# Max-plus stage of a graph and feed-forward layer: weight steps of one engine moved from its bias operand into TensorE's product, token shares changed

## The chip, the cores and the metric

The kernel runs on one core of a Trainium2 chip. The metric is the device time of one execution in microseconds (us); lower is better. Engines: TensorE (PE in the profile, its weight loads PEld), VectorE (DVE), ScalarE (ACT), GpSimd (POOL) and SyncE (SP, which here only issues DMAs).

## The reference, cut to what matters

`x` is 64 graphs x 256 nodes x 256 features, 16,384 tokens in all. The part that the change touches is `t`, a product of tokens and weights in which addition takes the place of multiplication and the maximum that of the sum, for 1,024 outputs of 256 features each.

```python
x = x + gnn(layernorm(x), adj, ...)            # two matrix products, RMS norm, SiLU
xx = layernorm(x)                              # [T = 16384, D = 256]
t = max over d of (xx[:, None, :] + Wt[None, :, :]) + bt        # [T, F = 1024]
cvx = max over p of (t * sl_cvx + of_cvx)      # 8 lines
ccv = min over p of (t * sl_ccv + of_ccv)
trop = s * cvx + (1 - s) * ccv                 # s = sigmoid(alpha)
classical = gelu(xx @ Wc + bc)
g = sigmoid(xx @ Wg + bg)
x = x + (g * trop + (1 - g) * classical) @ Wd + bd
```

## The kernel before

Five stages follow one another: weight preparation (`stage_prepare`), the graph part (`stage_gnn`), the second norm (`stage_norm`), the max-plus stage (`stage_tropical`) and the feed-forward rest (`stage_ffn`). Each begins when the one before it has ended on all engines.

The max-plus stage walks `t` as a chain over the features d. Instead of the running maximum itself it holds the maximum less the token's present term, so that a step is one addition and one maximum with 0: `chain = relu(chain + (x[d] - x[d+1]) + (w[d] - w[d+1]))`. TensorE adds the token difference: it multiplies a 0/1 matrix (`pick`, which picks one of 32 rows in each of three bfloat16 parts, so that their sum has the precision of float32) by the token differences `ax`, into a PSUM tile that it accumulates on. ScalarE then does the relu in place with the weight difference `dw` as its bias, one value a partition; a partition is one of 128 outputs.

The tokens are shared out over three engines, each with its own form of the chain:

- ScalarE: 6 blocks of 970 tokens (`A_WIDE`), 4 pairs of output tiles, 256 features, 2 tiles: 12,288 steps (line 1027). TensorE's product for one is an A pass (line 980): two matmuls, 512 and 458 columns.
- VectorE: 9 blocks of 980 tokens (`V_WIDE`), taking two features a step: 9,216 steps (line 1061). It takes the maximum of the PSUM tile, the odd token row (`row`, loaded broadcast over partitions) and a weight `cut`. Here the weight differences already come through TensorE: `vwt` has, below the 96 picking rows, three rows with the parts of the weights, against rows of ones in `vx`. That is a V pass (line 995), over 128 rows.
- GpSimd: the remaining 1,744 tokens, without TensorE, adding (line 942) and taking the maximum (line 945) on a running tile `grun`.

The order on TensorE is written out: `span` repeats A A V A V A V, 256 times in a body that loops 12 times. There are two PSUM tiles a consumer (`achain`, `vchain`, g = 0 and 1), used in turn; each pass waits until its consumer has ended on its tile (`a_relued`, `v_maxed`), and each step waits for its pass (`a_summed`, `v_summed`). SyncE issues, in one order, the row loads (a ring of eight rows, each waiting for VectorE to be done with the old one), the loads of `vwt`, `vx` and `ax`, and the stores. The weight parts that `vwt` takes lie in a scratch tensor in HBM (`wp_d`), written in `stage_prepare`.

Of the kernel before, what the change touches and what calls it, by code (L numbers as in the profile page):

```python
# [32 lines left out]
A_WIDE, V_WIDE = 970, 980  # L33
# [19 lines left out]
class Shared:  # L53


    def __init__(self, nc, ctx, io):
# [20 lines left out]

        self.wp_d = dram("wp_scratch", [PARTS, 2, FT // 2 * (D // 2) + UNIT // 2, P], BF16)
# [12 lines left out]
    def hold_weights(self, ctx):  # L91

        self.wt = ctx.enter_context(self.nc.sbuf_tensor("wt", [P, self.FT, self.D + 1], F32))
        self.dw = ctx.enter_context(self.nc.sbuf_tensor("dw", [P, self.FT, self.D], F32))
        self.cut = ctx.enter_context(self.nc.sbuf_tensor("cut", [P, self.FT, self.D // 2], F32))
# [19 lines left out]
def stage_prepare(s):  # L115
# [3 lines left out]
    with ExitStack() as ctx:  # L119
# [7 lines left out]
        C3 = 1  # L127
        dwf = sb("p_dw", [P, FT, NQ])
# [10 lines left out]
        with nc.Block() as block:  # L139
            @block.sync  # L140
            def _(sp):
# [14 lines left out]
                for m in range(PARTS):  # L156
                    for g in range(2):
                        sp.dma_start(s.wp_d[m, g, 0:FT // 2 * NQ, :].rearrange("(n p) f -> p n f", p=NQ),
                                     part[:, m, 0].rearrange("p (n g f) -> p n g f", g=2, f=P)[:, :, g])\
                            .then_inc(ws_out, 16)  # L160
                        sp.dma_start(s.wp_d[m, g, FT // 2 * NQ:], part[0:UNIT // 2, m, 0, g * P:(g + 1) * P])\
                            .then_inc(ws_out, 16)
                sp.wait_ge(ws_out, 16 * PARTS * 2 * 2)
# [25 lines left out]
            def _(dve):  # L189
# [6 lines left out]
                dve.tensor_tensor(s.dw[:], s.wt[:, :, 0:D], s.wt[:, :, 1:D + 1], ALU.subtract)\  # L196
                    .then_inc(w_done, 1)
                dve.tensor_tensor(dwf[:, :, 0:1], s.wt[:, :, 0:1], s.wt[:, :, 1:2], ALU.subtract)\
                    .then_inc(w_done, 1)
                dve.tensor_tensor(dwf[:, :, 1:NQ - 1], s.wt[:, :, 1:D - 4:2], s.wt[:, :, 3:D - 2:2],  # L200
                                  ALU.subtract).then_inc(w_done, 1)
                dve.tensor_copy(dwf[:, :, NQ - 1:NQ], s.wt[:, :, D - 3:D - 2]).then_inc(w_done, 1)
# [544 lines left out]
def stage_tropical(s):  # L747
# [25 lines left out]
    UQ = UNIT // 2  # L773
    XR = 8
# [4 lines left out]
    with ExitStack() as ctx:  # L779
# [8 lines left out]
        pick = sb("t_pick", [SEL, UNIT, P], BF16)  # L788
# [13 lines left out]
        vwt_in = [sem("t_vwt_in0"), sem("t_vwt_in1")]  # L802
# [15 lines left out]
        with nc.Block() as block:  # L818
            @block.sync
            def _(sp):  # L820
# [10 lines left out]

                def load_vwt(n):
# [4 lines left out]
                def rows(b, n, q):  # L837

                    with sp.Fori(0, UQ // XR) as i:
                        m = sp.snap(n + i * (2 * XR))  # L840
                        for r in range(XR):
                            sp.wait_ge(v_maxed, m + (2 * r + 2))
                            sp.dma_start(row[:, r], s.dx_d[ds(i * (2 * XR) + (2 * (q + r) + 1), 1), ds(v_begin(b), VW)]
                                         .rearrange("a t -> (a t)").partition_broadcast(P)).then_inc(row_in[r], 16)
# [14 lines left out]
                def unit(c, i, k):  # L859
# [6 lines left out]
                    n = sp.snap(c * (SPANS * V_SPAN) + (i * V_SPAN + k * UNIT))  # L866
                    rows(b, n, u * UQ)
                    load_vwt(Q * NU + u + 1)
                    if u == 0:
                        load_vx(b, NU - 1)  # L870
                        store_v(c * 3 + (Q - 1) // 4, (Q - 1) % 4, n)
                    else:
                        load_vx(b1, u - 1)
                    if kk == 0 and au == 0:
                        load_ax(c * 2 + R // 4, NU - 1)
                    elif kk == 0:
                        load_ax(a1, au - 1)
                    elif kk == 1:
                        load_ax(a1, au)
                    if kk == 1 and au == 0:  # L880
                        store_a(c * 2 + (R - 1) // 4, (R - 1) % 4, c * (SPANS * A_SPAN) + R * PASSES)

                sp.dma_start(pick[:], io["sel"]).then_inc(const_in, 16)
# [3 lines left out]
                sp.wait_ge(wt_pad, 2)  # L887
                load_vwt(0)
                sp.wait_ge(room_clear, 4)
                with sp.Fori(0, NC) as c:  # L890
                    for i in range(SPANS):
                        for k in range(3 * NU):

                            with sp.Fori(c, c + 1) as here:
                                unit(here, i, k)
                store_a(NA - 1, 3, NA * 4 * PASSES)
                store_v(NV - 1, 3, NV * 4 * PASSES // 2)
                for half in range(2):
                    sp.wait_ge(vwt_in[half], (NV * 4 * (NU // 2) + 1 - half) * 32)
# [8 lines left out]
            def _(pool):  # L908
                pool.memset(vx[SEL:P], 0.0).then_inc(pad_done, 1)
                pool.wait_ge(pad_done, 1)  # L910
                pool.memset(vx[SEL:ROWS], 1.0).then_inc(pad_done, 1)
                pool.wait_ge(pad_done, 2)
# [47 lines left out]
            def _(pe):  # L960
                pe.wait_ge(pick_done, 4)
                pe.wait_ge(pad_done, 2)

                def span(i):
                    na, nv = pe.snap(i * A_SPAN), pe.snap(i * V_SPAN)

                    vw = pe.snap(i * (3 * NU * 16) + 32)
# [44 lines left out]
            def _(act):  # L1012
                act.sem_inc(a_relued, 2)

                def unit(r, pair, u):
# [520 lines left out]
```

## Time and profile before

| | us |
|---|---|
| median of 3 runs | 15808.76 |
| lowest and highest | 15803.55, 15808.91 |
| the profiled execution | 15809.44 |
| its span in the profile | 15807.2 |
| max-plus stage in it | 1427 to 13365 |

| engine | busy us | share of the span |
|---|---|---|
| PE | 14121.4 | 89% |
| DVE | 14142.2 | 89% |
| ACT | 14604.6 | 92% |
| POOL | 11960.8 | 76% |

Busy time is the union of an engine's instructions. It says neither that an engine was at its peak nor which one the others wait for. In a row of a group the mean length of one instruction can be longer than busy time by count, where neighbours overlap. "[0.39 <-PE ...]" behind a row is the idle time ahead of it and what ended it.

### The profile page before, as it was taken

The page shows a single profiled execution, that of the slowest core. Times are in us where ns is not written, and L with a number is a line of the kernel's source. Part 1 is how long each engine was busy: PE and PEld are TensorE (multiplying, and loading weights), DVE is VectorE, ACT ScalarE, POOL GpSimd, SP SyncE. Part 2 cuts the span into 40 slices and gives each one's busy share as a digit, 9 for nine tenths or more (in the row PEclk, how much of TensorE's full clock was granted, in tenths as well). Part 3 has the DMA queues.
Part 4 walks back from the last instruction along what each step waited for, and adds up shares of the span by engine and source line. Part 5 has one row for each costly group of instructions (what it writes and reads, how often), then busy time and mean ns, then how long its engine had stood idle before and what let it go on. Part 6 is the DMA issues. An engine that isn't in the chain of part 4 may idle for free. (4 is left out here: it accounts for less than half of the span.)

```text
span 15807.2 us, 245409 instructions
## 1 busy us (share of the span) xinstructions
PE 14121.4 (89%) x53324; PEld 5039.8 (32%) x53324; DVE 14142.2 (89%) x12929; ACT 14604.6 (92%) x15112; POOL 11960.8 (76%) x4678
## 2 busy tenths in 40 slices
PE   8996999999989899899999999999999998898998
PEld 5663222222222222222222222222222222444444
DVE  7776999999999999999999999999999998999998
ACT  3446999999999999999999999999999999999998
POOL 2325999999999999999999999999999980000000
PEclk9997999999999999999999999999999999999999
DMA  1118777777777777777777777777777775111111
GB/s 54 46 43 301 241 250 248 251 245 244 250 247 252 242 246 251 247 247 257 248 247 244 249 250 247 247 246 249 249 248 244 247 245 187 47 48 52 47 50 43
DMA packets 1013209, 3201.02 MB, mean 203 GB/s; under 512 B 126871, under 2 KB 300631, under 8 KB 1012253
## 3 DMA queue, kind: packets, MB, share of 16 engines
q1 hardware_dynamic: 941564, 2725.82, 51.9%
q0 software_dynamic: 70784, 464.34, 7.7%
q8 instruction: 466, 7.63, 0.2%
q14 instruction: 395, 3.23, 0.1%
HBM read 3027.52 MB, written 162.19 MB: 202 GB/s over the span
## 5 line engine op out<-in xcount | busy, mean ns | idle before, releaser
L1027 ACT ACTIVATE t_achain<-t_achain,dw 128x970 f32<-128x970 f32 x12240 | 11780.1, 1061 | 133.8 <-PE t_achain L980 109.4
L1061 DVE SCALAR_TENSOR_TENSOR t_vchain<-t_row,cut,t_vchain 128x980 f32<-128x980 f32 x9144 | 10780.0, 1239 | 1071.3 <-PE t_vchain L995 1048.2
L980 PE MATMUL t_achain<-t_ax,t_pick 96*128 96x512 bf16 (+1 forms) x24576 | 7191.3, 374 | 1141.0 <-ACT t_achain L1027 1063.2
L942 POOL TENSOR_TENSOR t_grun<-t_grun,t_grow 128x1744 f32<-128x1744 f32 x2040 | 7887.9, 3867 | 6.7
L995 PE MATMUL t_vchain<-t_vx,t_vwt 128*128 128x512 bf16 (+1 forms) x18432 | 5385.2, 373 | 52.1 <-DMA t_vwt<-wp_scratch 15.5
L945 POOL TENSOR_SCALAR t_grun<-t_grun,wt 128x1744 f32<-128x1744 f32 x2040 | 3476.7, 1704 | 0.1
L980 PEld LDWEIGHTS t_achain<-t_ax,t_pick 96*128 96x128 bf16 x24576 | 1506.9, 97 | 6143.2 <-ACT t_achain L1027 6028.7
L995 PEld LDWEIGHTS t_vchain<-t_vx,t_vwt 128*128 128x128 bf16 x18432 | 1568.0, 98 | 2746.3 <-DVE t_vchain L1061 1370.3
L1248 PE MATMUL f_chain<-f_t,f_diag 128*128 128x512 f32 x1536 | 804.1, 649 | 246.2 <-ACT f_chain L1363 211.6
L1350 ACT ACTIVATE f_piece<-f_t,f_rel,coef 128x1024 f32<-128x1024 f32 x768 | 919.6, 1230 | 0.9 <-DVE f_ccv L1456 0.2
L340 POOL TENSOR_TENSOR g_sqa<-g_sq 128x512 f32<-128x512 f32 x32 | 40.6, 1268 | 671.4 <-ACT g_sq L470 671.4
L1344 ACT ACTIVATE f_piece<-f_t,f_dif 128x1024 f32<-128x1024 f32 x384 | 461.0, 1232 | 83.2 <-DVE f_cvx L1478 83.2
L1248 PEld LDWEIGHTS f_chain<-f_t,f_diag 128*128 128x128 f32 x1536 | 299.7, 203 | 646.8 <-ACT f_chain L1363 246.6
L389 PE MATMUL g_ps_h<-g_agg,g_w 128*128 128x512 f32 x1024 | 450.6, 598 | 58.2 <-ACT g_agg L453 58.2
L1231 PE MATMUL f_ps_h<-f_xT,f_wg 128*128 128x512 f32 x1024 | 484.2, 606 | 0.0
L1231 PE MATMUL f_ps_h<-f_xT,f_wc 128*128 128x512 f32 x1024 | 474.1, 596 | 0.0
L1266 PE MATMUL f_ps_o<-f_wd,f_cl 128*128 128x256 f32 x2048 | 473.9, 380 | 0.0
L409 PE MATMUL g_ps_y<-g_w,g_h 128*128 128x256 f32 x2048 | 459.5, 380 | 4.6 <-ACT g_h L481 4.6
L1266 PEld LDWEIGHTS f_ps_o<-f_wd,f_cl 128*128 128x128 f32 x2048 | 390.1, 190 | 79.0 <-issue 28.7
L409 PEld LDWEIGHTS g_ps_y<-g_w,g_h 128*128 128x128 f32 x2048 | 388.2, 191 | 70.6 <-issue 20.2
L470 ACT ACTIVATE g_sq<-g_h 128x512 f32<-128x512 f32 x256 | 161.4, 631 | 263.8 <-DVE g_h L565 216.0
L481 ACT ACTIVATE g_h<-g_h,rw 128x512 f32<-128x512 f32 x256 | 163.4, 711 | 234.0 <-DVE g_h L587 234.0
(128 smaller groups left out, 6694.4 us busy)
## 6 DMA issues: line engine op xcount, KB each, us to landing
t_row<-dx_scratch SPq DMA_DIRECT2D x4608, 490.0 KB, 4.6
t_grow<-dx_scratch POOLq DMA_DIRECT2D x256, 1744.0 KB, 10.3
f_t<-t_scratch SPq DMA_DIRECT2D x128, 512.0 KB, 3.5
t_vx<-dxs_scratch SPq DMA_DIRECT2D x885, 61.2 KB, 2.5
t_scratch<-t_vout SPq DMA_DIRECT2D x74, 490.0 KB, 4.0
t_ax<-dxs_scratch SPq DMA_DIRECT2D x597, 60.6 KB, 2.1
dxs_scratch<-n_part SPq DMA_DIRECT2D x96, 256.0 KB, 3.8
t_scratch<-t_aout SPq DMA_DIRECT2D x50, 485.0 KB, 5.4
```

What stands on the lines that cost most here:

```text
L409: mm = pe.matmul(ps_y[:, t], h[:, par, f, t * P:(t + 1) * P], w2[:, f], start=(f == 0), stop=(f == FT - 1))
L942: pool.tensor_tensor(grun[:, f], old, src, ALU.add).then_inc(g_moved, 1)
L945: pool.tensor_scalar(grun[:, g], grun[:, g], BIG, s.wt[:, half * GF + g, e + 1:e + 2], ALU.min, ALU.max)\
L980: mm = pe.matmul(achain[g][:, lo:hi], pick[:, j, :], ax[0:SEL, u, lo:hi], start=(u == 0 and j == 0), stop=True, skip_group_check=True)
L995: mm = pe.matmul(vchain[g][:, lo:hi], vwt[g][:, n % 2, q, :], vx[:, u, lo:hi], start=(u == 0 and q == 0), stop=True, skip_group_check=True)
L1027: act.activation(achain[g][:, 0:AW], achain[g][:, 0:AW], ACT.Relu, bias=step)\
L1061: ins = dve.scalar_tensor_tensor(chain, row[:, r], cut, chain, ALU.max, ALU.max)
L1231: mm = pe.matmul(ps_h[:, slot, b * BANK:(b + 1) * BANK], w[:, c, f * P:(f + 1) * P], xT[:, par, c, b * BANK:(b + 1) * BANK], start=(c == 0 ...
L1248: mm = pe.matmul(chain[:, b * BANK:(b + 1) * BANK], diag[:, f, m], t[:, f % TR, b * BANK:(b + 1) * BANK], start=False, stop=True, skip_gro ...
L1266: mm = pe.matmul(ps_o[:, q % 2, k % OT], cl[:, par, f, k * P:(k + 1) * P], wd[:, f], start=False, stop=(f == FT - 1))
L1344: act.activation(piece[:, k % AR], ti, ACT.Relu, bias=dif[:, 2 * side + 1, f, p:p + 1], scale=dif[:, 2 * side, f, p:p + 1]).then_inc(piece ...
L1350: act.activation(piece[:, k % AR], ti, ACT.Identity, bias=rel[:, side, f, p:p + 1], scale=s.coef[:, 2 * side, f, p:p + 1]).then_inc(piece_ ...
```

## The change

ScalarE's chain takes its weights the way VectorE's already did. `pick` gives way to two tiles `awt`, one for each output tile of the pair, with the 96 picking rows and below them three rows with the parts of the weight differences; `ax` gets rows of ones below its 96 (two more memsets on GpSimd), and the A pass contracts over all 128 rows. ScalarE's step is a relu without a bias. The weight differences of all features are cut in three parts in `stage_prepare` and written to a new scratch tensor `ws_d`, and SyncE loads them in halves of 16 features while the other half is in use; TensorE waits for them (`awt_in`). SyncE's row loads are written out by halves of a unit for that. The shares become 6 x 976, 9 x 992 and 1,600 tokens. The number of passes and steps stays.

```diff
-A_WIDE, V_WIDE = 970, 980
+A_WIDE, V_WIDE = 976, 992
...
+        self.ws_d = dram("ws_scratch", [PARTS, 2, FT // 2 * D + UNIT, P], BF16)
...
+        C3 = DH + 1
...
+                        for c in range(DH):
+                            sp.dma_start(s.ws_d[m, g, 0:FT // 2 * D, :].rearrange("(n p) f -> p n f", p=D)
+                                         [c * P:(c + 1) * P], part[:, m, c].rearrange("p (n g f) -> p n g f", g=2, f=P)
+                                         [:, :, g]).then_inc(ws_out, 16)
...
-        pick = sb("t_pick", [SEL, UNIT, P], BF16)
+        awt = [sb(f"t_awt{g}", [P, UNIT, P], BF16) for g in range(2)]
...
+                def load_awt(n, half):
+
+                    at = (n // NU % (FT // 2)) * D + n % NU * UNIT + half * HA
+                    for g in range(2):
+                        sp.dma_start(awt[g][SEL:ROWS, half * HA:(half + 1) * HA, :], s.ws_d[:, g, at:at + HA, :])\
+                            .then_inc(awt_in[half], 16)
...
-                    rows(b, n, u * UQ)
-                    load_vwt(Q * NU + u + 1)
...
+                    rows(b, n, u * UQ + half * XR)
+                    if half == 0:
+                        load_vwt(Q * NU + u + 1)
+                        if kk == 0:
+                            load_awt(R * NU + au, 1)
+                        elif kk == 1:
+                            load_awt(R * NU + au + 1, 0)
...
                     elif kk == 1:
+                        load_awt(R * NU + au + 1, 1)
                         load_ax(a1, au)
...
+                    elif kk == 2:
+                        load_awt(R * NU + au + 2, 0)
...
+                        if j % HA == 0 and g == 0:
+                            pe.wait_ge(awt_in[j // HA], aw + n * 32)
                         pe.wait_ge(a_relued, na + (p + 1))
...
-                            mm = pe.matmul(achain[g][:, lo:hi], pick[:, j, :], ax[0:SEL, u, lo:hi],
+                            mm = pe.matmul(achain[g][:, lo:hi], awt[g][:, j, :], ax[:, u, lo:hi],
...
-                                act.activation(achain[g][:, 0:AW], achain[g][:, 0:AW], ACT.Relu, bias=step)\
-                                    .then_inc(a_relued, 1)
...
+                                act.activation(achain[g][:, 0:AW], achain[g][:, 0:AW], ACT.Relu).then_inc(a_relued, 1)
```

How the instructions stand. ScalarE, the first steps of the max-plus stage, before:

```order
L1033 ISA
L1027 ISA [waits t_a_summed]
L1027 ACTIVATE t_achain<-t_achain,dw 128x970
L1021 REGISTER_ALU
L1027 ISA [waits t_a_summed]
L1027 ACTIVATE t_achain<-t_achain,dw 128x970
```

and of the changed kernel:

```order
L1056 ISA
L1053 ACTIVATE t_achain<-t_achain 128x976 [waits t_a_summed]
L1048 REGISTER_ALU
L1053 ACTIVATE t_achain<-t_achain 128x976 [waits t_a_summed]
L1048 REGISTER_ALU
```

The instruction that set the bias's address, and carried the wait for TensorE, is gone; the wait stands on the step itself.

TensorE, the first passes of the stage, before:

```order
L977 ISA [waits t_ax_in0]
L980 MATMUL t_achain<-t_ax,t_pick 128x512 [waits t_a_relued]
L980 MATMUL t_achain<-t_ax,t_pick 128x458
L977 REGISTER_ALU
L980 MATMUL t_achain<-t_ax,t_pick 128x512 [waits t_a_relued]
```

and of the changed kernel:

```order
L1004 ISA [waits t_ax_in0]
L1005 ISA [waits t_awt_in0]
L1008 MATMUL t_achain<-t_ax,t_awt 128x512 [waits t_a_relued]
L1008 MATMUL t_achain<-t_ax,t_awt 128x464
L1005 REGISTER_ALU
L1008 MATMUL t_achain<-t_ax,t_awt 128x512 [waits t_a_relued]
```

The wait for the new weights comes in ahead of a pass, here and after each 32 A passes; later ones stand on the register step that is already there.

SyncE, behind the eight row loads of a unit (the last of them, then what follows), before:

```order
L843 DMA t_row<-dx_scratch 128x980
L839 REGISTER_ALU
L839 COMPARE_AND_BRANCH
L835 DMA t_vwt<-wp_scratch 3x2048 x2
L828 ISA
L828 DMA t_vx<-dxs_scratch 32x980
```

and of the changed kernel:

```order
L855 DMA t_row<-dx_scratch 128x992
L848 DMA t_vwt<-wp_scratch 3x2048 x2
L842 DMA t_awt<-ws_scratch 3x2048 x2
L834 ISA
L834 DMA t_vx<-dxs_scratch 32x992
```

The loop over the rows is written out, and two loads of ScalarE's weights come in ahead of the loads of the token differences.

## Rows read from the trace of the kernel before

**Rows 1.** page, part 5: count | busy us, mean ns | idle before, releaser

```profile
L1027 ACT ACTIVATE t_achain<-t_achain,dw 128x970 f32<-128x970 f32 x12240 | 11780.1, 1061 | 133.8 <-PE t_achain L980 109.4
L1061 DVE SCALAR_TENSOR_TENSOR t_vchain<-t_row,cut,t_vchain 128x980 f32<-128x980 f32 x9144 | 10780.0, 1239 | 1071.3 <-PE t_vchain L995 1048.2
```

**Rows 2.** windows: the whole max-plus stage, busy us and instructions of each engine

```profile
1427.00:13365.00 11938.00, 10771.16 (x43008) 3074.75 (x43006) 10861.33 (x9215) 11826.37 (x12288) 11513.75 (x4356) 0.99 0.73 247
```

**Rows 3.** waits, 5000 to 9000 us: us in total, times, longest us

```profile
DVE t_vchain L1061 <- PE t_vchain L995: 353.3, 1034, 7.5
```

**Rows 4.** timeline of one round: start us, duration us, engine line op, tiles

```profile
13356.85 0.58 PE L980 MATMUL t_achain<-t_ax,t_pick 96*128 96x512 bf16 x2
13357.80 0.59 PE L980 MATMUL t_achain<-t_ax,t_pick 96*128 96x512 bf16 x2 [0.38 <-ACT t_achain L1027]
13358.23 0.58 PE L995 MATMUL t_vchain<-t_vx,t_vwt 128*128 128x512 bf16 x2
13358.76 0.59 PE L980 MATMUL t_achain<-t_ax,t_pick 96*128 96x512 bf16 x2
13359.19 0.58 PE L995 MATMUL t_vchain<-t_vx,t_vwt 128*128 128x512 bf16 x2
13359.72 0.58 PE L980 MATMUL t_achain<-t_ax,t_pick 96*128 96x512 bf16 x2
13360.25 0.59 PE L995 MATMUL t_vchain<-t_vx,t_vwt 128*128 128x512 bf16 x2
13360.68 0.58 PE L980 MATMUL t_achain<-t_ax,t_pick 96*128 96x512 bf16 x2
```

**Rows 5.** timeline of one engine: unbroken runs of ScalarE and of VectorE

```profile
13279.86 82.69 ACT L1027 ACTIVATE t_achain<-t_achain,dw 128x970 f32<-128x970 f32 x86
...
4983.38 3.53 DVE L1061 SCALAR_TENSOR_TENSOR t_vchain<-t_row,cut,t_vchain 128x980 f32<-128x980 f32 x3 [0.24 <-PE t_vchain L995]
```

**Rows 6.** timeline, norm and GNN stages: ScalarE instructions without a bias

```profile
1186.16 1.02 ACT L707 ACTIVATE n_dxT<-n_ps 128x1024 f32<-128x1024 f32 x1 [1.09 <-PE n_ps L690]
1187.08 1.02 ACT L708 ACTIVATE n_part<-n_ps 128x1024 bf16<-128x1024 f32 x1
...
913.16 1.05 ACT L453 ACTIVATE g_agg<-g_ps_a 128x512 f32<-128x512 f32 x2
...
43.60 0.63 PE L378 MATMUL g_ps_a<-g_adjT,g_xn 128*128 128x256 f32 x2
44.27 0.60 ACT L453 ACTIVATE g_agg<-g_ps_a 128x512 f32<-128x512 f32 x1 [2.38 <-PE g_ps_a L378]
```

**Rows 7.** timeline near 5002 us: single instructions and who released them

```profile
5001.35 1.06 ACT L1027 ACTIVATE t_achain<-t_achain,dw 128x970 f32<-128x970 f32 x1
...
5001.94 0.58 PE L995 MATMUL t_vchain<-t_vx,t_vwt 128*128 128x512 bf16 x2
5002.47 0.11 PEld L980 LDWEIGHTS t_achain<-t_ax,t_pick 96*128 96x128 bf16 x2 [0.43 <-ACT t_achain L1027]
...
5002.73 1.24 DVE L1061 SCALAR_TENSOR_TENSOR t_vchain<-t_row,cut,t_vchain 128x980 f32<-128x980 f32 x1 [0.39 <-PE t_vchain L995]
```

**Rows 8.** timeline at a turn of TensorE's loop

```profile
5423.79 2.00 ACT L1027 ACTIVATE t_achain<-t_achain,dw 128x970 f32<-128x970 f32 x2 [6.75 <-PE t_achain L980]
```

**Rows 9.** page, part 6: DMA issues, count, KB each, median us to landing

```profile
t_vx<-dxs_scratch SPq DMA_DIRECT2D x885, 61.2 KB, 2.5
```

**Rows 10.** timeline of the weight preparation

```profile
13.13 1.97 PE L174 MATMUL p_psw<-ident,p_dw 128*128 128x128 f32 x8 [13.13 <-DVE p_dw L202]
25.27 0.50 SPq L161 DMA_DIRECT2D wp_scratch<-p_part  x1
```

**Rows 11.** timeline of the start of the max-plus stage

```profile
1413.06 6.63 POOL L909 MEMSET t_vx<- 32x7840 bf16 x1 [14.87 <-POOLq L630]
1444.14 0.99 PE L995 MATMUL t_vchain<-t_vx,t_vwt 128*128 128x512 bf16 x2 [15.54 <-DMA t_vwt<-wp_scratch]
```

**Rows 12.** GpSimd's additions: duration ns min/median/max, first and last start us

```profile
L942 POOL TENSOR_TENSOR t_grun<-t_grun,t_grow x2040: 3846/3865/3900, 1454.4 to 12962.9; 128x1744 f32<-128x1744 f32 x186
```

More of the change, by code:

```diff
@@ L837, in rows @@
                 def rows(b, n, q):
[L839 to L844, printed above, removed]
+                    at = sp.snap(v_begin(b))
+                    for r in range(XR):
+                        sp.wait_ge(v_maxed, n + (2 * r + 2))
+                        sp.dma_start(row[:, r], s.dx_d[2 * (q + r) + 1, ds(at, VW)].partition_broadcast(P))\
+                            .then_inc(row_in[r], 16)
                 def store_v(b, vpair, n):
@@ L865, in unit @@
                     b1, a1 = c * 3 + (Q + 1) // 4, c * 2 + (R + 1) // 4
-                    n = sp.snap(c * (SPANS * V_SPAN) + (i * V_SPAN + k * UNIT))
-                    rows(b, n, u * UQ)
-                    load_vwt(Q * NU + u + 1)
[L869 to L877, printed above, removed]
+                    n = sp.snap(c * (SPANS * V_SPAN) + (i * V_SPAN + k * UNIT + half * (2 * XR)))
+                    rows(b, n, u * UQ + half * XR)
[5 more added lines that the diff above has]
+                            load_awt(R * NU + au + 1, 0)
+                        if u == 0:
+                            load_vx(b, NU - 1)
+                            store_v(c * 3 + (Q - 1) // 4, (Q - 1) % 4, n)
+                        else:
+                            load_vx(b1, u - 1)
+                        if kk == 0 and au == 0:
+                            load_ax(c * 2 + R // 4, NU - 1)
+                        elif kk == 0:
+                            load_ax(a1, au - 1)
                     elif kk == 1:
+                        load_awt(R * NU + au + 1, 1)
                         load_ax(a1, au)
-                    if kk == 1 and au == 0:
-                        store_a(c * 2 + (R - 1) // 4, (R - 1) % 4, c * (SPANS * A_SPAN) + R * PASSES)
-                sp.dma_start(pick[:], io["sel"]).then_inc(const_in, 16)
+                        if au == 0:
+                            store_a(c * 2 + (R - 1) // 4, (R - 1) % 4, c * (SPANS * A_SPAN) + R * PASSES)
+                    elif kk == 2:
+                        load_awt(R * NU + au + 2, 0)
+                for g in range(2):
+                    sp.dma_start(awt[g][0:SEL], io["sel"]).then_inc(const_in, 16)
                 for u in range(NU - 1):
@@ L892, in _ @@
                         for k in range(3 * NU):
-                            with sp.Fori(c, c + 1) as here:
-                                unit(here, i, k)
+                            for half in range(2):
+                                with sp.Fori(c, c + 1) as here:
+                                    unit(here, i, k, half)
                 store_a(NA - 1, 3, NA * 4 * PASSES)
@@ L898, in _ @@
                 for half in range(2):
+                    sp.wait_ge(awt_in[half], (NA * 4 * NU + 1 - half) * 32)
                     sp.wait_ge(vwt_in[half], (NV * 4 * (NU // 2) + 1 - half) * 32)
@@ L908, in _ @@
             def _(pool):
[L909 to L912, printed above, removed]
+                for n, x in enumerate((vx, ax)):
+                    pool.memset(x[SEL:P], 0.0).then_inc(pad_done, 1)
+                    pool.wait_ge(pad_done, 2 * n + 1)
+                    pool.memset(x[SEL:ROWS], 1.0).then_inc(pad_done, 1)
+                    pool.wait_ge(pad_done, 2 * n + 2)
                 for x in (*aout, *vout):
@@ L1013, in _, with unit @@
                 act.sem_inc(a_relued, 2)
-                def unit(r, pair, u):
+                def unit(r, u):
                     n = act.snap(r * PASSES + u * (2 * UNIT))
@@ L1019, in unit @@
                         for g in range(2):
-                            step = s.dw[:, ds(pair * 2 + g, 1), ds(u * UNIT + j, 1)].rearrange("p a b -> p (a b)")
                             act.wait_ge(a_summed, n + (2 * j + g + 1))
```

49 lines of the change are left out of this document (24 added, 25 removed).

## The prediction, made before the changed kernel had run

> **What bounds the kernel now.** I read the busy table of the page first. It names no single bound: TensorE, VectorE and ScalarE are each about 90% busy over the span. The windows split it. The max-plus stage takes 11,938 us of the 15,809, and in it ScalarE is busy 11,826 us, VectorE 10,861 and GpSimd 11,514 [rows 2]. So the page's costliest groups come next: 12,240 recorded ScalarE steps with 134 us of idle time before them, and VectorE steps with 1,071 us, nearly all spent waiting for TensorE [rows 1]. Over 4,000 us in mid-stage VectorE waits 353 us in 1,034 waits, one in each round of 3.84 us [rows 3]. ScalarE is the engine that never waits.
>
> A "round" is the pattern that TensorE repeats 3,072 times: A A V A V A V, where an A pass feeds ScalarE and a V pass feeds VectorE. In the timeline a round lasts 3.83 us [rows 4], and 86 ScalarE steps without a break take 82.69 us, which is 0.960 us from one end to the next (82.69 less a last duration of 1.06 to 1.14, by 85) [rows 5]. Four of them are 3.838 us: the round is ScalarE's four steps. 3,072 rounds of 3.838 are 11,790 us; the other 148 us of the stage are its start and the turns of the loops, as the one where ScalarE stands 6.75 us [rows 8]. VectorE's three steps need 3 x 1.145 = 3.435 us (3.53 less 1.24, by 2) [rows 5], so it has 0.4 us to spare.
>
> GpSimd ends its share at about 12,967 us, 400 us ahead of the stage's end; it is close behind ScalarE, and would be the next bound if the others sped up by more than 3% [rows 12].
>
> **The change, part by part.**
>
> *ScalarE without a bias.* What a step costs beyond its columns is the term that decides. A column is 0.83 ns: (1.02 - 0.60) us by 512, from a 1024- and a 512-column step without a bias [rows 6], rounded up, since both are rounded to 10 ns. With the bias a step is then 0.960 - 970 x 0.83 ns = 0.155 us beyond its columns. Without a bias the trace has two steps in a row, reading PSUM, 0.92 us apart for 1024 columns, so 0.07 us beyond them; and a pair of 512 columns takes 1.05 us, which less one of 0.60 is 0.45, so 0.025 [rows 6]. I take 0.055, nearer to the longer step: one of 976 columns costs 0.81 + 0.055 = 0.865 us. Bounds: 0.840 and 0.880 by those pairs, and 0.965 (0.960 plus six columns) if nothing is saved where the output goes to PSUM. Four steps: 3.46 us.
>
> The Trainium skill, "ScalarE: Activation LUTs", section "What ACT_TABLE_LOAD costs", says that a [128,1] pointer operand adds about 93 ns to an ACTIVATE and that neighbours overlap by about 93 ns. If that overlap is the pointer's read, this kernel gains nothing, since its steps stand back to back. The trace speaks against that reading: the pair without a bias overlaps too (1186.16 + 1.02 against 1187.08) [rows 6].
>
> *Wider shares.* VectorE's steps go from 980 to 992 columns: 12 x 1.04 ns = 12.5 ns, so 1.158 us each and 3.47 us a round. The two engines are then level. TensorE's columns a round go from 6,820 to 6,880. A passes now contract over 128 rows instead of 96; V passes always did, and both take 0.58 to 0.59 us [rows 4], so the added rows cost nothing. Weights were already reloaded for each pass. TensorE is occupied 0.43 us a pass (13357.80 to 13358.23, 13360.25 to 13360.68), seven of them 3.0 us, less than 3.47 [rows 4].
>
> *What is late next.* With both consumers at 3.47 us, TensorE's fixed order decides. It takes passes in order and stops at one whose consumer isn't done; all behind it wait. Two rounds hold this loop: a V pass that has waited for VectorE, then the A pass behind it (0.43); that pass until ScalarE has ended on it: 0.59 in TensorE, 0.04 to the release (43.60 + 0.63 against 44.27), 0.98 for the step (0.60 for 512 columns, so 0.17 + 0.81) [rows 6], together 1.61; three more ScalarE steps 2.60; release of the next A pass 0.05 (5001.35 + 1.06 against 5002.47); that A pass ahead of a V pass 0.43; the V pass until VectorE has ended: 0.59 + 0.21 (5001.94 + 0.58 against 5002.73) + 1.255 = 2.06 [rows 7]; release of the V pass that began the loop, 0.05. Sum 7.23 us, 3.62 a round. It is above 3.47 of both engines, so it holds. The same loop with today's durations (1.04 for the step, 0.960 apart, VectorE 1.24) is 3.78 if the biased step is released in 0.04 us and 3.86 if in 0.21, around the 3.84 seen; today it hides behind ScalarE. Bounds for the new round: 3.475 (order costs nothing) to 3.705 (ScalarE's release stays at 0.21: 0.17 more in two rounds). I take 3.62, nearest to the rows without a bias, whose wait stands on the instruction itself as in the changed kernel's order.
>
> *Gain of the stage:* (3.838 - 3.62) x 3,072 = 670 us. The 148 us around the rounds I leave, as no loop over them changes; they could shrink by half at most, if waits hide in each other.
>
> *Added loads and waits.* Of each 32 rounds SyncE issues 8 small weight loads for ScalarE's passes (4 pairs), behind the eight row loads, and TensorE gets four waits for them, each on a register step that was there. Behind such a wait stand all later passes of both kinds. The shortest lead is 5.3 rounds, 19 us, for a load like t_vx's that lands in 2.5 us [rows 9]. I cost them at nothing; if SyncE's row loads came late by the four to eight issues of half a microsecond, the ring of eight rows (19 us) covers it. Without that cover a late load costs its delay once in eight rounds: 1 us late is 384 us in all.
>
> *Preparation.* 24 transposes instead of 8 (1.97 us for eight: +3.9), two ScalarE and two VectorE steps on 3072 columns instead of 1024 (2 x 1.7 + 2 x 2.1 = +7.7), 30 DMA issues instead of 12 at 0.50 us (+9) [rows 10]. Sum +21 us, nothing beside it, since the next stage waits for their landing. Between +12 (issues hidden) and +35 (their packets of 256 bytes queue up).
>
> *Start of the stage.* Two more memsets of 6.63 us on GpSimd ahead of TensorE's first pass [rows 11]. The first V pass waits to 1444.14 us for its weights anyhow, so most hides; the memsets of the output tiles that SyncE waits for before row loads move 13 us. +7 us, between 0 and 14.
>
> *GpSimd:* 1,600 columns instead of 1,744. Its 11,510 us by 1600/1744 are 10,560; it ends at about 12,040 us, between that and 12,990 if nothing scaled. The stage ends at 1,427 + 28 + 3,072 x 3.62 + 148 = 12,724: covered. With 1,744 columns it would not have been; the wider shares cost about 0.02 us a round, 60 us, inside the 3.62.
>
> **Sum.** Against the profiled execution of 15,809.4 us (span 15,807.2): -670 + 21 + 7 = -642, so 15,167; the runs' median is 0.7 us below that execution and changes nothing.
>
> **Rivals.**
> - *The order costs nothing* and the round falls to the engines' 3.475 us: 15,167 - 0.145 x 3,072 = 14,722. For it: VectorE's release is 0.21 us only in some rounds. Against: the waits of TensorE in today's rounds stand where the walk above puts them. 8%.
> - *The bias was free for back-to-back steps* (the skill's overlap rule read the other way): ScalarE's step grows by its six columns to 0.965, the round to 3.858. 15,809 + 0.020 x 3,072 + 28 = 15,898, slower. It is decided per step: with less than 8 ns saved (5 for the columns and 28 us by 12,288 steps) the change loses. For it: no row shows a step without bias from PSUM to PSUM. Against: the 0.067 of rows 6. 4%.
> - *Late weights or rows:* TensorE's new waits cost about 1 us each; 15,167 + 384 = 15,550. For it: SyncE's queue is in order and its loads come in bursts. Against: 19 us of lead. 8%.
> - *GpSimd doesn't scale* and sets the end at 12,990: 15,167 + 266 = 15,433. 2%.
>
> **How the numbers follow.** Forecast 78%, 15,167; its own range is 15,050 (0.840 a step: 3 x 0.025 in two rounds, 115 us) to 15,430 (a round of 3.705). It holds most of the chance, so the range asked for is nearly the same: 15,030 to 15,430. 0.2% of this kernel, 32 us, is about what a measurement tells from no change. Faster by more than that 0.93 (all cases but the free bias, less some for what I don't see), within it 0.02, slower 0.05.
>
> **What would show it.** Right: ScalarE's steps in a row 0.840 to 0.880 us apart; a round of 3.58 to 3.70 us; waits for the other on TensorE, ScalarE *and* VectorE, ScalarE's now in every second round; GpSimd done 600 us or more ahead of the stage's end; no wait for t_awt over a microsecond outside the start; the next stage beginning some 20 us later. Wrong: ScalarE steps 0.95 apart or more, an unbroken VectorE, or TensorE waiting for DMA.

## The result, and the profile after

The changed kernel takes 15,071.5 us (median of four runs, 15,066.3 to 15,075.7) against 15,806.3 us of the kernel before on the same chip: a ratio of 0.9535, with a 95% interval from 0.9518 to 0.9552. The forecast was 15,167 us. The time is 95 us below it and inside the range. So the direction and the main mechanism can be read off, but the sum is off in several of its smaller terms, and they are told one by one below.

First, the two costliest groups of the page of the changed kernel (busy us, mean ns of one, idle us before them and what ended most of it), which answer to [rows 1]. GpSimd's group stands with them:

```profile
L1053 ACT ACTIVATE t_achain<-t_achain 128x976 f32<-128x976 f32 x12240 | 10880.1, 989 | 308.1 <-PE t_achain L1008 145.5
L1085 DVE SCALAR_TENSOR_TENSOR t_vchain<-t_row,cut,t_vchain 128x992 f32<-128x992 f32 x9144 | 10759.5, 1251 | 362.7 <-PE t_vchain L1023 301.4
L968 POOL TENSOR_TENSOR t_grun<-t_grun,t_grow 128x1600 f32<-128x1600 f32 x2040 | 7273.8, 3566 | 6.7
```

ScalarE's steps lost 900 us of busy time although each has six columns more, and the idle time before them rose from 134 to 308 us. VectorE's idle time fell from 1,071 to 363 us. Before, ScalarE hardly ever waited; now both engines wait a little. The window over the whole max-plus stage (length; then busy us and instructions of TensorE, its weight loads, VectorE, ScalarE and GpSimd; granted clock, share of the DMA engines, GB/s) answers to [rows 2]:

```profile
1456.00:12651.00 11195.00, 10265.50 (x42144) 3193.48 (x43008) 10842.41 (x9216) 10920.87 (x12288) 10653.21 (x4356) 1.00 0.77 263
```

The same 12,288 and 9,216 steps now fit into 11,195 us instead of 11,938. ScalarE is busy 97.6% of that, VectorE 96.9%, GpSimd 95.2%: no row of busy time names a bound on its own. The waits over 5000 to 9000 us (us in total, times, longest), which answer to [rows 3]:

```profile
PE t_achain L1008 <- ACT t_achain L1053: 124.6, 564, 0.4
DVE t_vchain L1085 <- PE t_vchain L1023: 113.2, 453, 7.8
PE t_vchain L1023 <- DVE t_vchain L1085: 107.6, 512, 0.5
ACT t_achain L1053 <- PE t_achain L1008: 39.7, 74, 7.0
```

4,000 us hold 1,106 rounds of 3.617 us. By this view TensorE waits for ScalarE about once in two rounds and for VectorE about once in two, and VectorE for TensorE somewhat less often. ScalarE's own waits are nearly all missing here, because this view leaves out idle times as short as its 0.13 us. The times of the single records show them: over the stage ScalarE stands idle before 1,571 of its steps and VectorE before 1,557, each about once in two rounds. That is the picture of a loop over two rounds. The timeline shows the loop itself (start, duration, engine and line, tiles, idle before it and its releaser):

```profile
9003.35 0.59 PE L1023 MATMUL t_vchain<-t_vx,t_vwt 128*128 128x512 bf16 x2 [0.20 <-DVE t_vchain L1085]
9003.78 1.13 PE L1008 MATMUL t_achain<-t_ax,t_awt 128*128 128x512 bf16 x4
...
9008.04 0.59 PE L1008 MATMUL t_achain<-t_ax,t_awt 128*128 128x512 bf16 x2 [0.21 <-ACT t_achain L1053]
...
9008.47 0.58 PE L1023 MATMUL t_vchain<-t_vx,t_vwt 128*128 128x512 bf16 x2
...
9009.27 5.89 DVE L1085 SCALAR_TENSOR_TENSOR t_vchain<-t_row,cut,t_vchain 128x992 f32<-128x992 f32 x5 [0.17 <-PE t_vchain L1023]
...
9010.58 0.59 PE L1023 MATMUL t_vchain<-t_vx,t_vwt 128*128 128x512 bf16 x2 [0.20 <-DVE t_vchain L1085]
```

A V pass waits for VectorE at 9003.35. The A pass behind it starts 0.43 later, and ScalarE's step on it and three more fill the time to the A pass at 9008.04, which waits for ScalarE. The V pass behind that one starts at 9008.47, VectorE stands idle until it begins its step at 9009.27, and the next V pass waits for that step until 9010.58. From 9003.35 to 9010.58 are 7.23 us, two rounds.

### Where the 738 us of span went

The span fell from 15,807.2 to 15,069.2 us. Cut at the first instruction of each stage:

| stage | before | after | difference |
|---|---|---|---|
| weight preparation | 27.4 | 46.6 | +19.2 |
| GNN and norm | 1385.7 | 1382.3 | -3.4 |
| max-plus stage, from its first memset | 11958.4 | 11226.8 | -731.6 |
| last stage | 2435.7 | 2413.6 | -22.2 |

The GNN and norm stages vary by some microseconds from run to run (1,387 to 1,391 us in other runs), so their 3 us mean nothing. In the max-plus stage the mean of the 3,072 rounds (those under 4.5 us, by the ends of ScalarE's steps) fell from 3.849 to 3.617 us, 713 us in all. What the longer rounds at the turns of the loops take above a normal one fell from 112.7 to 80.6 us, and the start got 13.4 us longer. -713 - 32 + 13 is -732, the stage's difference. (The excess also holds the long first round of the stage.)

### The profile page after: what moved, and what is told of

It reads as the page before. It is cut to its first block and busy times, and to the rows that moved or that the text cites. A ratio compares the mean times of both kernels' runs of the same rounds, so it can differ in the third digit from the quotient of the medians.

```text
span 15069.2 us, 231775 instructions
## 1 busy us (share of the span) xinstructions
PE 13620.3 (90%) x52476; PEld 5160.3 (34%) x53340; DVE 14129.2 (94%) x12931; ACT 13701.4 (91%) x15112; POOL 11113.2 (74%) x4680
## 5 line engine op out<-in xcount | busy, mean ns | idle before, releaser
L1053 ACT ACTIVATE t_achain<-t_achain 128x976 f32<-128x976 f32 x12240 | 10880.1, 989 | 308.1 <-PE t_achain L1008 145.5
L1085 DVE SCALAR_TENSOR_TENSOR t_vchain<-t_row,cut,t_vchain 128x992 f32<-128x992 f32 x9144 | 10759.5, 1251 | 362.7 <-PE t_vchain L1023 301.4
L1008 PE MATMUL t_achain<-t_ax,t_awt 128*128 128x464 bf16 (+1 forms) x24084 | 7010.9, 373 | 617.4 <-ACT t_achain L1053 349.8
L968 POOL TENSOR_TENSOR t_grun<-t_grun,t_grow 128x1600 f32<-128x1600 f32 x2040 | 7273.8, 3566 | 6.7
L1023 PE MATMUL t_vchain<-t_vx,t_vwt 128*128 128x480 bf16 (+1 forms) x18060 | 5324.7, 375 | 350.5 <-DVE t_vchain L1085 312.9
L1008 PEld LDWEIGHTS t_achain<-t_ax,t_awt 128*128 128x128 bf16 x24576 | 1643.3, 97 | 5002.1 <-ACT t_achain L1053 4522.1
L971 POOL TENSOR_SCALAR t_grun<-t_grun,wt 128x1600 f32<-128x1600 f32 x2040 | 3232.3, 1584 | 0.1
```

Source lines behind the costliest of these rows:

```text
L968: pool.tensor_tensor(grun[:, f], old, src, ALU.add).then_inc(g_moved, 1)
L971: pool.tensor_scalar(grun[:, g], grun[:, g], BIG, s.wt[:, half * GF + g, e + 1:e + 2], ALU.min, ALU.max)\
L1008: mm = pe.matmul(achain[g][:, lo:hi], awt[g][:, j, :], ax[:, u, lo:hi], start=(u == 0 and j == 0), stop=True, skip_group_check=True)
L1023: mm = pe.matmul(vchain[g][:, lo:hi], vwt[g][:, n % 2, q, :], vx[:, u, lo:hi], start=(u == 0 and q == 0), stop=True, skip_group_check=True)
L1053: act.activation(achain[g][:, 0:AW], achain[g][:, 0:AW], ACT.Relu).then_inc(a_relued, 1)
L1085: ins = dve.scalar_tensor_tensor(chain, row[:, r], cut, chain, ALU.max, ALU.max)
```

## The experiments

Unless a diff says otherwise, each is an edit of the changed kernel. Shared theory: the gain is the bias that ScalarE no longer reads, and what is left over both engines' own time is the fixed order of TensorE's passes. Each time is a median beside runs of the kernel before on the same chip.

### The bias put back

```diff
-act.activation(achain[g][:, 0:AW], achain[g][:, 0:AW], ACT.Relu)
+act.activation(achain[g][:, 0:AW], achain[g][:, 0:AW], ACT.Relu, bias=s.wt[:, 0, D:D + 1])
```

The column read is zero, and its address is fixed. The last step of each chain, which writes `aout`, gets the same bias. Weights in the product, waits, loads, shares and the number of steps are those of the changed kernel.

> The changed kernel, but ScalarE's steps are given a bias again: one fixed column of zeros, so the result stays and no instruction has to set an address. If it is the read of the per-partition bias that costs the time, ScalarE's steps come 0.965 to 0.970 us apart again, it bounds the round at 3.86 to 3.88 us, and the kernel takes 15,071 + 3,072 x 0.25 = about 15,850 us. If the cost lay in the instruction that set the bias's address, or in the wait that stood on it, the time stays at 15,071 to 15,100.

Measured: 15,808.0 us (15,805.4 to 15,817.6, ten runs), ratio 0.9997 [0.9988, 1.0007]. The whole gain is gone, although the wider shares are still there: with the bias they gain nothing. The group of ScalarE's steps, and an unbroken stretch of its timeline:

```profile
L1054 ACT ACTIVATE t_achain<-t_achain,wt 128x976 f32<-128x976 f32 x12240 | 11818.1, 1199 | 100.4 <-PE t_achain L1008 99.8
```

```profile
5099.38 51.43 ACT L1054 ACTIVATE t_achain<-t_achain,wt 128x976 f32<-128x976 f32 x53
```

53 steps in 51.43 us; less a last one of 1.20 and divided by 52 they end 0.966 us apart (0.965 as the median over the single records). Without the bias they end 0.877 apart. Both have 976 columns from PSUM to PSUM, so reading one value of bias for each partition costs 0.088 us a step. Four of them make the round of 3.860 us, and ScalarE bounds it alone again, with an idle time of 100 us in the whole stage. The step and the round are those expected. The time is 42 us below the expected 15,850, of which 11 us are a slip in that sum (15,071 + 768 is 15,839); the rounds grew by 0.243 us and not 0.25 (21 us), and the excess at the turns is 67 us, where the changed kernel has 81. The Trainium skill, "ScalarE: Activation LUTs", section "What ACT_TABLE_LOAD costs", gives about 93 ns for a [128,1] pointer operand. The 0.088 us measured here are close to it, and they come on top of each step even where steps stand back to back.

### The old steps of ScalarE, only without a bias

Edits of the kernel *before*. The last step of each chain loses its bias too, and the weight differences of ScalarE's part are left out of the result:

```diff
-A_WIDE, V_WIDE = 970, 980
+A_WIDE, V_WIDE = 976, 992
-act.activation(achain[g][:, 0:AW], achain[g][:, 0:AW], ACT.Relu, bias=step)
+act.activation(achain[g][:, 0:AW], achain[g][:, 0:AW], ACT.Relu)
```

> The kernel before with the new shares and ScalarE's steps without a bias, the weight differences of ScalarE's part left out altogether: no added loads, waits, rows of the product, preparation or memsets. Theory: those cost nothing in the rounds (3.617), only 19 us of preparation and 3 at the start; but this kernel has the loops and code positions of the kernel before, whose turns cost some 30 and whose last stage takes 22 us more: 15,071 - 22 + 22 + 0 to 30 = 15,070 to 15,100 us, with rounds of 3.617. Rival, the weights in the product cost time in the rounds: a round of 3.60 or less here.

Measured: 15,074.8 us (15,070.0 to 15,076.9), ratio 0.9533 [0.9518, 0.9547], against 15,071.5 for the changed kernel. The round is 3.618 us, the excess at the turns 80 us. The page's group for ScalarE:

```profile
L1027 ACT ACTIVATE t_achain<-t_achain 128x976 f32<-128x976 f32 x12240 | 10880.6, 989 | 298.0 <-PE t_achain L980 134.4
```

It is the same to the nanosecond in its mean. Here the A passes contract over 96 rows, SyncE loads no weight differences for them, and TensorE waits for none. So those parts of the change cost nothing in the rounds: removing the bias, with the wider shares, pays 0.23 us a round, and putting the weights in the product is free there. The equality of the two times hides a balance: this kernel's preparation is 27.5 us instead of 46.6, and its last stage 2,436.3 us instead of 2,413.6; the rest, 9 us more in the GNN and norm stages and 10 less in the max-plus stage, nearly cancels.

### The old kernel with a bias at a fixed address

Edit of the kernel *before*; ScalarE's steps keep a bias of their own shape, but a zero one:

```diff
-step = s.dw[:, ds(pair * 2 + g, 1), ds(u * UNIT + j, 1)].rearrange("p a b -> p (a b)")
+step = s.wt[:, 0, D:D + 1]
```

> The kernel before with a fixed column of zeros as ScalarE's bias, the weight differences of ScalarE's part left out: the bias is still read, but no instruction sets its address. In the kernel before the rounds take 3.849 us on average, with four steps of 0.9595 being 3.838. Theory, the address instruction makes up the difference: rounds of 3.838 to 3.840, 3,072 x 0.009 = 28 us less in the stage, 15,780 us. Rival, it is something else (SyncE's bursts, the turns of VectorE's loop): 3.849 and 15,810.

Measured: 15,759.7 us (15,755.8 to 15,763.0), ratio 0.9965 [0.9953, 0.9978], some 20 us below what was expected of it. Its round is 3.841 us against the 3.849 of the kernel before (26 us over 3,072 rounds), and the excess at the turns is 78.9 us instead of 112.7. So the computed address costs little in the rounds, 0.008 us in four steps, and some 34 us at the turns.

The single records say at which turns. ScalarE's loop turns every 128 rounds, 24 times in the stage, and every second time TensorE's loop turns with it. At the twelve turns where ScalarE's loop turns alone, the kernel before loses 34.3 us, this one 0.0, and the changed kernel 0.7; at the others they differ little (62.6, 64.3 and 68.0 us). One of the twelve in the kernel before:

```profile
2931.80 2.05 ACT L1024 ACTIVATE t_aout<-t_achain,dw 128x970 f32<-128x970 f32 x2
2935.71 3.92 ACT L1027 ACTIVATE t_achain<-t_achain,dw 128x970 f32<-128x970 f32 x4 [1.87 <-issue]
```

ScalarE waits for no other engine there: by the records of its sequencer, behind the branch that ends its loop, its next instruction comes 2.38 us later, where the kernel with a fixed address shows 0.22 us. The changed kernel has lost that cost as well, which is where its turns got shorter. The edit takes away the computed address and, with it, one instruction for each step of the loop, and the wait moves to the step. Whether the turn costs time because of the address or because of how long the loop's code is, or where it lies, isn't separated by this run.

### The old shares

```diff
-A_WIDE, V_WIDE = 976, 992
+A_WIDE, V_WIDE = 970, 980
```

> The changed kernel with the old shares, 970, 980 and 1,744 tokens. The rounds become 0.024 us shorter (3.59 to 3.60), but GpSimd needs its 11,530 us from 1,470 us on, ends at 13,000 and sets the stage's end: 13,000 + 2,418 = about 15,420 us. The rival, that the shares don't matter and only the bias did: 15,071 - 74 = about 15,000.

Measured: 15,432.4 us (15,429.8 to 15,434.1), ratio 0.9759 [0.9743, 0.9775], as expected. The round is 3.595 us, shorter than the changed kernel's, and ScalarE is done at 12,583 us. The stage ends with GpSimd, whose row (durations min/median/max, first and last start) is:

```profile
L968 POOL TENSOR_TENSOR t_grun<-t_grun,t_grow x2040: 3842/3866/3902, 1493.2 to 13001.0; 128x1744 f32<-128x1744 f32 x186
```

GpSimd's last such step starts at 13,001 us, some 420 us behind ScalarE's end. Half of the gain would have been lost without new shares: 361 of the 735 us.

### A narrower step on ScalarE, and one on VectorE

Two kernels, each leaves out 48 columns of every step of one engine, TensorE's passes staying as they are:

```diff
-act.activation(achain[g][:, 0:AW], achain[g][:, 0:AW], ACT.Relu)
+act.activation(achain[g][:, 0:AW - 48], achain[g][:, 0:AW - 48], ACT.Relu)
```

> The changed kernel, but ScalarE's step leaves out the last 48 of its 976 columns, TensorE's passes as they are: 0.040 us less a step. Theory, the loop through TensorE's order bounds the round: four of these steps stand in a loop of two rounds, so 0.080 us a round less (3.617 to 3.537), 15,071 - 246 = about 14,825 us. Rival, ScalarE itself bounds (four steps of 0.877 are 3.51): 0.143 a round less, down to VectorE's 3.474, about 14,630. Rival, VectorE bounds: no change.

Measured: 14,826.1 us (14,823.9 to 14,832.2), ratio 0.9377 [0.9361, 0.9392]; the round is 3.538 us, 0.080 shorter.

```diff
-chain = vchain[g][:, 0:VW]
+chain = vchain[g][:, 0:VW - 48]
-row[:, r, 0:VW]
+row[:, r, 0:VW - 48]
```

> The changed kernel, but VectorE's step leaves out the last 48 of its 992 columns, TensorE's passes as they are: 0.050 us less a step. Theory, the loop through TensorE's order: one such step in two rounds, so 0.025 us a round less, 15,071 - 77 = about 14,995 us. Rival, VectorE bounds: 0.11 us a round less, down to ScalarE's 3.507, about 14,735. Rival, ScalarE bounds: no change.

Measured: 14,994.5 us (14,991.6 to 14,998.5), ratio 0.9483 [0.9467, 0.9499]; the round is 3.591 us, 0.026 shorter.

Both came within two microseconds of what the loop over two rounds gives. That loop holds four ScalarE steps and one VectorE step in two rounds, so 48 columns take 4 x 48 x 0.83 ns / 2 = 0.080 us off a round on ScalarE, and 48 x 1.04 / 2 = 0.025 on VectorE. Were the round ScalarE's four steps, it would have fallen by 0.143 in the first, until VectorE's 3.474 stopped it, and not at all in the second; were it VectorE's three steps, not at all in the first and by 0.11 in the second, down to ScalarE's 3.507. Neither engine bounds the changed kernel alone, and a column taken off each of ScalarE's steps is worth about three taken off VectorE's (0.080 by 0.026). The waits over 5000 to 9000 us of the first:

```profile
ACT t_achain L1053 <- PE t_achain L1008: 104.8, 472, 5.3
DVE t_vchain L1085 <- PE t_vchain L1023: 29.0, 12, 6.0
```

and of the second:

```profile
DVE t_vchain L1086 <- PE t_vchain L1023: 191.9, 553, 7.1
ACT t_achain L1053 <- PE t_achain L1008: 29.5, 13, 6.3
```

The engine that got faster is the one whose waits this view now counts. The other still waits, but too shortly for the view: by the single records VectorE stands idle before 1,445 steps in the first (129 us over the stage, 365 in the changed kernel), and ScalarE before 1,570 in the second (222 us, against 308). So both engines still stand in the loop.

### Another order of the passes

The round becomes A A V A A V V; nothing else is touched:

```diff
+a_pass(4 * t + 2)
+a_pass(4 * t + 3)
 v_pass(3 * t + 1)
-a_pass(4 * t + 3)
 v_pass(3 * t + 2)
```

> The changed kernel with TensorE's passes in the order A A V A A V V instead of A A V A V A V: the same passes and steps. If the order of the passes bounds the round, the longest loop of two rounds is now: a V pass at the end of a round that waited for VectorE, the A pass behind it 0.43, to ScalarE's end 1.61, one more ScalarE step 0.87, release 0.05, an A pass ahead of a V pass 0.43, to VectorE's end 2.06, two more VectorE steps 2.32, release 0.05. Sum 7.82, 3.91 us a round, 0.285 more than the 3.62 of the same sum for the old order: 15,071 + 876 = about 15,945 us, slower than the kernel before. Rival, ScalarE's own four steps bound (3.51): no change beyond 30 us.

Measured: 15,936.6 us (15,934.7 to 15,937.3), ratio 1.0078 [1.0061, 1.0095]. The same instructions in another order are 865 us slower than the changed kernel and slower than the kernel before. Each engine now waits in every round, as its timeline shows:

```profile
5000.10 3.60 ACT L1053 ACTIVATE t_achain<-t_achain 128x976 f32<-128x976 f32 x4 [0.40 <-PE t_achain L1008]
...
5003.22 6.12 DVE L1085 SCALAR_TENSOR_TENSOR t_vchain<-t_row,cut,t_vchain 128x992 f32<-128x992 f32 x5 [0.49 <-PE t_vchain L1023]
...
5003.87 3.60 ACT L1053 ACTIVATE t_achain<-t_achain 128x976 f32<-128x976 f32 x4 [0.17 <-PE t_achain L1008]
...
5007.89 1.84 ACT L1053 ACTIVATE t_achain<-t_achain 128x976 f32<-128x976 f32 x2 [0.42 <-PE t_achain L1008]
```

Four ScalarE steps take 3.60 us and then there is a hole; the round is 3.898 us. ScalarE stands before 3,086 steps for 1,030 us in all and VectorE before 3,087 for 1,091. The expected 15,945 us were closer than the walk behind them: 7.82 less 7.23 is 0.59 us in two rounds, 0.295 a round and not 0.285, which gives 15,977 us. Measured were 0.281 a round. So the walk foretold the price of the order to within 5%, 41 us, and the smaller miss is due to that slip.

### Shares worked out from the loop

```diff
-A_WIDE, V_WIDE = 976, 992
+A_WIDE, V_WIDE = 932, 1016
```

GpSimd gets 1,648 tokens. ScalarE's columns count four times in the loop and VectorE's once, so columns are moved from ScalarE to the other two until VectorE's three steps are as long as the loop.

> The changed kernel with shares of 932 (ScalarE), 1016 (VectorE) and 1,648 (GpSimd) tokens. In the loop of two rounds stand four ScalarE steps and two A passes, but one VectorE step and two V passes: a column of ScalarE's costs 4 x 0.83 + 2 x 0.42 = 4.2 ns in two rounds, one of VectorE's 1.04 + 0.84 = 1.9, and VectorE's has 9 tokens to ScalarE's 6. Theory: 44 columns less there and 24 more here give 3.617 - 0.092 + 0.023 = 3.548, VectorE's own three steps 3 x 1.183 = 3.549, so a round of 3.55; the stage ends at 12,437, GpSimd at 12,426 us, in all 12,437 + 2,418 = about 14,855 us. Rival, the wider matmuls and rows bring a new wait (VectorE and the loop are now level, and so is GpSimd): a round of 3.58 or more, 14,950 and above.

Measured: 14,880.4 us (14,878.1 to 14,883.2), ratio 0.9411 [0.9398, 0.9423]. It is 191 us faster than the changed kernel, and the fastest of those here that compute everything. Its round is 3.550 us in the median and 3.554 in the mean, VectorE's 3 x 1.183 us. The expected time was 25 us lower, of which the mean round, 3.554 for 3.548, is 19. The waits over 5000 to 9000 us, and the window of the stage:

```profile
ACT t_achain L1053 <- PE t_achain L1008: 33.7, 21, 6.7
DVE t_vchain L1085 <- PE t_vchain L1023: 30.7, 10, 7.2
```

```profile
1460.00:12400.00 10940.00, 10269.67 (x41918) 3088.19 (x42779) 10860.02 (x9166) 10548.40 (x12222) 10912.40 (x4344) 1.00 0.81 274
```

VectorE waits ten times in 4,000 us, at the turns only. ScalarE waits in every round again by its single records (3,090 times in the stage), too shortly for this view. GpSimd is busy in 10,912 of 10,940 us: it is done at 12,428 us and ScalarE at 12,459. Here three engines end nearly together, so other shares should hold little more; none were tried.

### Three small instructions more on VectorE, long before

The last stage of the changed kernel is 22 us shorter, though no line of it was touched. The kernel *before* got three tiny VectorE instructions in its preparation:

```diff
+for k in range(3):
+    dve.tensor_scalar(rest[:, 0, 0:8], s.wt[:, 0, 0:8], 1.0, None, ALU.mult).then_inc(pad_s, 1)
+    dve.wait_ge(pad_s, k + 1)
```

> The kernel before with three tiny VectorE instructions more in the preparation, whose result goes nowhere; they shift VectorE's code behind them. In the changed kernel the last stage takes 22 us less, five times 4.8 us at turns of its loop, where VectorE stands still. Theory, where VectorE's code lies decides: the last stage takes 2,413 instead of 2,436 us here too, about 15,787 us. Rival, it is something else in the changed kernel: 2,436 us and 15,810.

Measured: 15,787.1 us (15,780.7 to 15,790.7), ratio 0.9983 [0.9974, 0.9993]; as expected it got faster by adding work. Its rounds are unchanged (3.848 us) and its last stage is 2,411.4 us instead of 2,435.7. Where VectorE starts again at a turn of the last stage's loop, the timeline of the kernel before has:

```profile
13997.19 1.28 DVE L1450 SCALAR_TENSOR_TENSOR f_cvx<-f_t,coef,f_piece 128x1024 f32<-128x1024 f32 x1 [7.20 <-ACT f_piece L1350]
```

and the changed kernel:

```profile
13276.70 1.28 DVE L1474 SCALAR_TENSOR_TENSOR f_cvx<-f_t,coef,f_piece 128x1024 f32<-128x1024 f32 x1 [2.16 <-issue]
```

There are five such turns, 6.6 to 7.2 us each before, 2.0 to 2.2 in the changed kernel and 1.9 with the three instructions more: some 24 us in all. The two programs differ only in these three instructions and their semaphore, and their work was over 13,000 us earlier; what they still change at the turns is the place of VectorE's code behind them. All runs agree with that: the last stage takes 2,436 to 2,437 us in the three kernels with the old code of VectorE, and 2,412 to 2,414 in the changed kernel and the six made from it. Why the place matters was not tried.

## Why the prediction was right, and where it was not, by its steps

**ScalarE's step (0.865 us, between 0.840 and 0.880).** Right within its bounds. Steps in a row start 0.864 us apart in the changed kernel; by their ends, which is how the 0.960 of the kernel before was read, it is 0.877, 0.012 more than forecast. Of the two rows without a bias the longer one (0.880) was the better guide [rows 6]. Four steps are 3.51 us and not 3.46, so ScalarE's own time lies above VectorE's 3.474. The rival in which the bias was free for back-to-back steps (0.965) is out: with the bias put back a step is 0.965, without it 0.877, in otherwise one kernel.

**The order of the passes sets the round (3.62 us).** Right in its mechanism: 7.23 us for two rounds in the timeline, 3.617 in the mean, with the wait of ScalarE and of VectorE in every second round. That the sum fits to 0.01 us is in part luck. The step that ScalarE begins after a wait ends 1.58 us after its pass begins (1.61 in the walk), and the three steps behind it take 2.63 (2.60): the two misses cancel. The releases were well read: in the median ScalarE starts 0.037 us and VectorE 0.220 us after its pass has ended (0.04 and 0.21 in the walk). The two narrower kernels gave what the walk gives, the reordered one nearly so, and none of them a bound by one engine. The rival in which the order costs nothing is out, with its 3.475 us as with the 3.51 that ScalarE's four steps really take; the order costs about 0.11 us a round.

**The gain of the rounds (670 us).** Mis-sized, 43 us too small. The subtraction was made from a round of 3.838, four times 0.960. The mean of the kernel before is 3.849: the steps in [rows 5] are a stretch without a break, and it was taken for all of them. 0.011 x 3,072 = 34 us; the rest is 3.617 for 3.62. Of the 0.011, 0.008 goes away when the bias's address is fixed. A mean over the stage would have shown it: 11,938 less the 112.7 of the turns, by 3,072, is 3.849.

**The 148 us around the rounds, left as they are.** This step failed. 34 of the 148 us belonged to the rounds (the point above), and the others did not stay. They were called untouched because no loop over them changes, but the steps with a computed address had a cost there: the excess at the turns fell by 32 us, and the kernel before with a fixed address showed the same fall (34 us, all of it where ScalarE's loop turns alone) with the bias still read. That a part is not edited doesn't mean that it stays, if the change takes an instruction out of the loop that turns there.

**Added loads and waits (nothing).** The term is right. How long the small weight loads take to land isn't known: their row in the list of DMA issues has no such time, and the 8.1 us of `t_awt`'s other row are those of two large loads at the start of the stage.

```profile
t_awt<-ws_scratch SPq DMA_DIRECT2D x770, 12.0 KB
t_awt<-in_sel SPq DMA_DIRECT2D x2, 768.0 KB, 8.1
```

What is shown is that they are never late: in the waits over the whole stage none of TensorE's is put down to a DMA, and the kernel without these loads has the same rounds (3.618 for 3.617). The rival of late weights is out.

**Preparation (+21 us).** Measured +19.2. The timeline of the changed kernel, which answers to [rows 10]:

```profile
12.96 4.14 PE L179 MATMUL p_psw<-ident,p_dw 128*128 128x128 f32 x24 [12.96 <-DVE p_dw L207]
...
44.49 0.50 SPq L166 DMA_DIRECT2D wp_scratch<-p_part  x1
```

The transposes take 4.1 us where 5.9 were reckoned, which is the miss; the issues of half a microsecond go on to 45 us, as forecast.

**Start of the stage (+7 us).** Too small: ScalarE's first step comes 28.3 us after the stage's first memset instead of 15.0, +13.4 us. It was near the upper bound (14), since little hid; the row that answers to [rows 11] and the pass that waits for it are:

```profile
1449.10 6.60 POOL L937 MEMSET t_ax<- 3x7808 bf16 x1
...
1456.63 1.41 PE L1008 MATMUL t_achain<-t_ax,t_awt 128*128 128x464 bf16 x3 [40.95 <-POOL t_ax L937]
```

The two memsets stand wholly in front of the first A pass. What was taken as their cover, the wait of the first V pass for its weights, comes behind that pass. That wait is gone, and the long first rounds take 3 us less than before; this stands in the excess at the turns.

**GpSimd (done at 12,040 us).** It ended at 12,138, still 512 us ahead of ScalarE's last step (12,650), so it doesn't set the end of the stage; the sign asked for was 600 us or more. Its step went from 3,865 to 3,566 ns for 144 columns fewer, 2.08 ns a column, where a share in proportion would have given 3,546; with 2,040 such steps that is 41 us, and the scaling step beside it (1,704 to 1,584, where 1,563 were in proportion) adds 43. What the prediction says of the old shares, that GpSimd would not have been covered by them, is right.

**Last stage.** Not in the prediction at all: 22 us less, by the place of VectorE's code, as far as is shown above.

Added up, against the 15,167: rounds -43, turns -32, last stage -22, start +6, preparation -2, GNN and norm -3 give -96; the forecast was 95 us too high. All larger misses have one sign, so they didn't cancel.

## What to carry over

Where one engine feeds two others in a fixed order, write the loop of waits down before sharing out work: the longer of the two engines' own times is 3.51 us, the round is 3.62, and with another order of the same passes 3.90. The loop also says what a column is worth on each engine (here 0.080 us a round for 48 columns on the one and 0.026 on the other), which the equal busy shares hide, and the shares taken from it were another 191 us faster. Take the base of a subtraction from a mean over the whole stage, not from a clean stretch, and ask of "untouched" parts whether an operand or an instruction in them goes away. A median in a view belongs to the rows that have one: look which loads it is of.

## What was unexpected of the hardware

- A bias read from one column, one value a partition, costs a ScalarE step 0.088 us, also where steps stand back to back (0.965 against 0.877 us from end to end, 976 columns from PSUM to PSUM).
- With the bias's address fixed instead of computed, a round of four steps is 0.008 us shorter, and the twelve turns of ScalarE's loop that it makes alone cost nothing instead of 34 us.
- Three tiny VectorE instructions in the preparation made the last stage, which comes over 13,000 us later, 24 us shorter.
- GpSimd's step fell by 2.08 ns a column, less than in proportion, so about 240 ns of it (3,566 - 1,600 x 2.08) don't depend on the width, as an estimate from these two widths. It gives 3,666 ns for the 1,648 columns of the kernel with other shares, which measured 3,663.
